# A graph network with recurrent windows and masked attention: a written-out work list for each engine, eight pooled PSUM banks, weights turned on the host, and two kinds of DVE work given to ScalarE

### Which function is being tuned?

```python
x = layernorm(x + L0(x, adj, ...))          # x: 128 batches x 128 nodes x 128 features
x = layernorm(x + L1(x, W, adj))

def L0(x, adj, Wg0, bg0, Wg1, bg1, Wih, Whh, bih, bhh):
    h = relu(einsum('ts,bsh->bth', adj, x @ Wg0 + bg0))
    h = relu(einsum('ts,bsh->bth', adj, h @ Wg1 + bg1))
    for p in range(1, 5):                   # windows of p nodes
        nw = T // p
        wins = h[:, :nw * p].reshape(B * nw, p, H)
        last = lstm_last(Wih[p-1], Whh[p-1], bih[p-1], bhh[p-1], wins)   # p LSTM steps, last hidden state
        h = h.at[:, arange(nw) * p + (p - 1)].set(last)
    return h

def L1(h, W, adj):                          # 4 heads of 32
    q, k, v = split(h @ W)
    attn = softmax(q @ k.T / sqrt(32) + where(adj == 0, -inf, 0))
    return attn @ v
```

### Which lines change?

- The table of start times is gone. Each engine has its own list of pieces, written out for all 8 groups, so the order may differ by engine and by group. A cell's pieces are listed one by one (`c` one gate's matmuls or activation, `a` `f` `d` cell arithmetic, `n` tanh, `u` hidden, `i` high cast, `j` low part), where before one step's DVE cell arithmetic and then one step's end were each a fixed block.
- All 8 PSUM banks form one pool. The PE list gives each piece its bank (`/3`), and PE waits until the piece that last held that bank is read out.
- The host turns the LSTM weights and biases; the 32 PE transposes that did it at the start are gone. The small loads have semaphores of their own, and the first activations are loaded on two queues.
- The high cast of the hidden state goes from DVE to ACT, for all sizes (256, 336, 512).
- The last normalisation (`result`) goes from DVE to ACT as a scale and an offset; POOL makes the offset with one more small operation for a quad.

The first words of the lists, and the code that carries it (letters are pieces, the first digit is the group, A to V are the 22 recurrent units):

```diff
-GATE_BANKS = 3
-MIX_BANKS = 2
+BANKS = 8
+HI_BY_ACT = (256, 336, 512)
+ORDER = {
+    "PE": """
+        0g00/0 0g10/1 0g01/2 0g11/3 0g02/4 0g12/5 0g03/6 0g13/7 0cA0/0 0g20/1 0cA2/2 0g30/3 0cA3/4 0g21/5 0g31/6
...
+    "ACT": """
+        0w00 0g01 0g11 0w01 0g03 0g13 0w11 0w02 0cA0 0w12 0cA2 0w03 0cA3 0g21 0nA 0g31 0w13 0iA 0cB0 0x 0cB2
...
+    "DVE": """
+        0g00 0g10 0w00 0P 0g02 0g12 0w01 0l0 0l1 0w11 0w02 0g20 0w12 0aA 0g30 0w03 0uA 0g22 0w13 0jA 0g32 0z 0aB
...
+def bank_emptied(*item):
+
+    last = BEFORE[item]
+    if last is None:
+        return None
...
+    return sem, after(sem, *last)
...
+        def run(engine, pieces):
+            for g, kind, *at in SEQUENCE[engine]:
+                pieces[kind](g, *at)
...
+            def bank_free(*item):
+
+                emptied = bank_emptied(*item)
+                if emptied:
+                    pe.wait_ge(S[emptied[0]], emptied[1])
...
-                for c in range(4):
-                    mm = pe.transpose(ps_gate[:, n % GATE_BANKS, c * P:(c + 1) * P], w_raw[:, 4 * n + c, :], ident[:])
...
+            def gate_mm(g, u, i):
+                p, t, c = UNITS[u][:3]
+                if i == I_:
+                    if p == 1:
+                        pe.wait_ge(S["graph_lo"], after("graph_lo", g, "l", u))
+                    else:
+
+                        pe.wait_ge(S["hidden_lo"], after("hidden_lo", g, "j", unit_before(u)))
...
+                bank_free(g, "c", u, i)
...
+            def hidden_high(g, u):
+
+                if UNITS[u][0] == 1 and g > 0:
+                    act.wait_ge(S["turned_mm"], after("turned_mm", g - 1, "o", u))
+                act.wait_ge(S["hidden_done"], after("hidden_done", g, "u", u))
+                act.activation(halves(u)[0], dense(hidden, u), ACT.Copy).then_inc(S["hidden_hi_act"], 1)
...
+            def normalise_result(g, q):
+                last = quad_before(g, q, 2)
+                if last:
+                    act.wait_ge(out_stored[q % 2], 16 * (g * (NQ // 2) + q // 2))
+                act.wait_ge(S["offset_done2"], after("offset_done2", g, "B", q))
+                for b in range(QB):
+                    r, at = q * QB + b, (q % 2) * QB + b
+                    ins = act.activation(result[:, at, :], z[:, at, :], ACT.Identity, bias=offset[:, r:r + 1],
+                                         scale=rstd[:, 1, r:r + 1])
+                ins.then_inc(S["out_done"], 1)
...
-                dve.tensor_copy(hi, dense(hidden[:, c, :], s)).then_inc(S["hidden_hi"], 1)
-                dve.wait_ge(S["hidden_hi"], after("hidden_hi", (c, s), g))
-                dve.tensor_tensor(lo, dense(hidden[:, c, :], s), hi, ALU.subtract).then_inc(S["hidden_lo"], 1)
...
+            def hidden_low(g, u):
+                hi, lo = halves(u)
+                dve.wait_ge(*hidden_hi(g, u))
+                dve.tensor_tensor(lo, dense(hidden, u), hi, ALU.subtract).then_inc(S["hidden_lo"], 1)
...
+    for name in ("L0_gnn_Wih", "L0_gnn_Whh"):
+        laid[name] = laid[name].transpose(0, 2, 1)
```

More of the change, by code:

```diff
@@ L45 @@
 VW = HD + 1
-GATE_BANKS = 3
-MIX_BANKS = 2
+BANKS = 8
 I_, F_, G_, O_ = range(4)
[L51 to L104, removed]
[4 rows of a table removed]
[L109 to L131, removed]
-}
@@ L135, in pieces_of @@
[L135 to L160, removed]
@@ L163, in plan @@
[L163 to L201, removed]
-    if END in kinds and TAIL in kinds:
-        assert at[TAIL, ("norm1", 0)] > at[END, ("mix", NQ - 1, 1)]
-        assert all(at[TAIL, ("mix", q, 0)] > at[END, ("out", q + 2)] for q in range(2))
-    return order
@@ L298 @@
-EARLY = {_sem: sum(kind == TAIL and _sem in dict(signals(piece)) for kind, piece in CLOSING[:_CELL_END])
-         for _sem in ("mix_mm", "score_mm", "expo_mm")}
-def bank_of(sem, banks, key, g):
-    n = order_of(sem, g).index(key)
-    if not isinstance(g, int) or g < NG - 1 or n < EARLY[sem]:
-        return n % banks, n - banks
-    turn, extra = n - EARLY[sem], 1
-    place = turn % (banks + extra)
-    if turn < extra:
-        return banks, None
-    if turn < banks + extra:
-        return (EARLY[sem] + place - extra) % banks, EARLY[sem] + place - extra - banks
-    return (banks if place < extra else (EARLY[sem] + place - extra) % banks), n - banks - extra
+UNITS = [(1, 0, b // CB, b % CB, QB, T) for b in range(0, GB, QB)]
@@ new lines, with gates_of, unit_before @@
+UNITS += [(p, t, c, 0, CB, T // p) for p in range(2, MAX_SKIP + 1) for t in range(p) for c in range(CHAINS)]
+LAST = [len(UNITS) - CHAINS + c for c in range(CHAINS)]
+HI_BY_ACT = (256, 336, 512)
+OUT_DONE = "out_done"
+def gates_of(u):
+    return (I_, G_, O_) if UNITS[u][1] == 0 else (I_, G_, F_, O_)
+def unit_before(u):
+    p, t, c = UNITS[u][:3]
+    if p == 1:
+        return u - 1 if u % 2 else LAST[c]
+    return NQ - 1 - (CHAINS - 1 - c) * (NQ // CHAINS) if (p, t) == (2, 0) else u - CHAINS
@@ new lines, in words @@
+def words(engine):
+    for word in ORDER[engine].split():
+        item, _, bank = word.partition("/")
+        at = tuple(ord(x) - ord("A") if x.isupper() else int(x) for x in item[2:])
+        yield (int(item[0]), item[1], *at), bank
+SEQUENCE = {engine: [item for item, _ in words(engine)] for engine in ORDER}
+BANK = {item: int(bank) for item, bank in words("PE")}
+SIGNALS = {
+    "PE": {"g": ["graph_mm"], "c": ["gate_mm"], "o": ["turned_mm"], "t": ["mix_mm"], "q": ["mix_mm"], "k": ["mix_mm"],
+           "v": ["mix_mm"], "s": ["score_mm"], "h": ["mix_mm"], "e": ["expo_mm"], "m": ["mix_mm"]},
+    "ACT": {"g": ["graph_h"], "c": ["gate_act"], "n": ["tanh_done"], "i": ["hidden_hi_act"], "t": ["hi_done"],
+            "q": ["hi_done"], "k": ["hi_done"], "v": ["hi_done"], "e": ["expo_done"], "r": ["out_done"], "w": ["w_hi_done"],
+            "x": ["wqkv_hi_done"]},
+    "DVE": {"g": ["graph_u"], "l": ["graph_lo"], "a": ["input_done"], "f": ["forget_done"], "d": ["cell_done"],
+            "u": ["hidden_done"], "i": ["hidden_hi_dve"], "j": ["hidden_lo"], "y": ["y_done"], "b": ["stats_done1"],
+            "B": ["stats_done2"], "r": ["out_done_dve"], "x": ["x1_done"], "t": ["mix_evac"], "q": ["mix_evac"], "k": ["mix_evac"],
+            "v": ["mix_evac"], "s": ["max_done"], "p": ["shift_hi", "shift_lo"], "h": ["mix_evac"],
+            "m": ["recip_done", "mix_evac"], "w": ["w_lo_done"], "z": ["wqkv_lo_done"], "P": ["bias_sum", "bias_done"], "M": []},
+    "POOL": {"b": [n + "1" for n in ("pair_done", "half_done", "square_done", "eps_done", "rstd_done")],
+             "B": [n + "2" for n in ("pair_done", "half_done", "square_done", "eps_done", "rstd_done", "offset_done")],
+             "e": ["prob_lo_done"], "m": ["z_done"]},
+}
@@ new lines, with after @@
+COUNT = {}
+for _engine, _pieces in SIGNALS.items():
+    for _item in SEQUENCE[_engine]:
+        for _sem in _pieces[_item[1]]:
+            _counts = COUNT.setdefault(_sem, {})
+            _counts[_item] = len(_counts) + 1
+def after(sem, *item):
+    return COUNT[sem][item]
+EMPTIED = {"c": "gate_act", "o": "y_done", "s": "max_done", "e": "expo_done", "t": "mix_evac", "q": "mix_evac",
+           "k": "mix_evac", "v": "mix_evac", "h": "mix_evac", "m": "mix_evac"}
+BEFORE = {}
+_held = {}
+for _item in SEQUENCE["PE"]:
+    BEFORE[_item] = _held.get(BANK[_item])
+    _held[BANK[_item]] = _item
@@ new lines, in bank_emptied, with quad_before @@
+def bank_emptied(*item):
+    last = BEFORE[item]
+    if last is None:
+        return None
+    g, kind, at = last[0], last[1], last[2:]
+    if kind == "g":
+        q, k = at
+        sem, last = (("graph_u", last), ("graph_h", last), ("graph_u", last), ("graph_lo", (g, "l", q)))[k]
+    elif kind == "o":
+        sem, last = "y_done", (g, "y", *at)
+    else:
+        sem = EMPTIED[kind]
+    return sem, after(sem, *last)
+def quad_before(g, q, back):
+    n = g * NQ + q - back
+    return (n // NQ, n % NQ) if n >= 0 else None
@@ L490, in build, with bank, size, chain @@
-        SMALL = 9
+        def bank(*item):
+            return ps[:, BANK[item], :]
+        def size(u):
+            return UNITS[u][4] * UNITS[u][5]
+        def chain(u):
+            return UNITS[u][2]
+        def dense(buf, u):
+            return buf[:, chain(u), 0:size(u)].rearrange("p (w b) -> p w b", b=UNITS[u][4])
+        def halves(u):
+            p, t, c = UNITS[u][:3]
+            if t == p - 1:
+                return columns(state_hi, u), columns(state_lo, u)
+            return dense(run_hi, u), dense(run_lo, u)
@@ L506, in _ @@
[L506 to L512 removed]
+            sp.dma_start(wg[:, 0, :], wg0).then_inc(wg_in[0], 16)
@@ L514, in _ @@
+            sp.dma_start(x_in[:, 2, :, :], xt_quads[0, 2]).then_inc(x_in_done[2], 16)
+            for p in range(1, MAX_SKIP):
+                for i in range(2):
+                    load_weights(sp, i, p)
+            sp.dma_start(wqkv_sb[:], wqkv).then_inc(wqkv_in, 16)
+            sp.dma_start(adj_sb[:], adj).then_inc(adj_in, 16)
             for q in range(NQ):
```

(170 more changed lines are left out.)

774 lines of the change are left out of this document (406 added, 368 removed), and 4 rows, old and new, of the table PACE.

### What does the profiler show before the change?

The page is one execution under the profiler, slowest core; times in us unless marked ns, Lnnn a source line. Parts: engine busy times, 40 slices in busy tenths (PEclk is TensorE's granted clock), DMA queues, the critical chain, the costliest instruction groups (busy, mean ns, idle before and its releaser), DMA issues.

```text
span 1113.8 us, 21315 instructions
## 1 busy us (share of the span) xinstructions
PE 903.5 (81%) x7889; PEld 640.7 (58%) x7889; DVE 914.3 (82%) x2030; ACT 592.4 (53%) x1130; POOL 383.4 (34%) x781
## 2 busy tenths in 40 slices
PE   5899899878988798887898789977998879875653
PEld 4657556755566556664576556765566635554332
DVE  3777897889888988889988998879888889888545
ACT  2766665537655475455655376544764556552311
POOL 3000401563026700465015630357004660266146
PEclk9999999989999899999999899999999989996765
DMA  7100132003210123002220123101220013100311
GB/s 197 34 19 1 46 78 69 12 22 87 76 37 21 57 76 77 11 12 66 76 68 12 35 79 80 29 21 38 77 57 12 11 48 89 37 21 20 80 35 39
DMA packets 88852, 54.68 MB, mean 49 GB/s; under 512 B 10000, under 2 KB 88752, under 8 KB 88752
## 3 DMA queue, kind: packets, MB, share of 16 engines
q1 hardware_dynamic: 86640, 52.28, 17.6%
q10 hardware_dynamic: 2112, 1.05, 0.3%
HBM read 19.48 MB, written 8.39 MB: 25 GB/s over the span
## 4 chain that ended last, share of the span: by engine, by line
DVE 36%; PE 33%; SPq 9%; POOL 8%; ACT 6%; issue 6%; DMA 2%; POOLq 0%; DVEq 0%
SPq L541 8%; DVE hidden L970 5%; PE ps_gate L707 4%; PE ps_gate L709 4%; PE ps_gate L708 4%; PE ps_gate L712 3%; PE ps_gate L714 3%; DVE stats L999 3%; PE ps_gate L713 3%; DVE result L1016 3%; DVE state_hi L978 3%; DVE row_max L1037 2%; DVE cell L951 2%; DVE run_lo L980 2%; POOL prob_lo L612 2%
## 5 line engine op out<-in xcount | busy, mean ns | idle before, releaser
L869 ACT ACTIVATE gate<-ps_gate,bias_half 128x512 f32<-128x512 f32 (+2 forms) x448 | 251.7, 562 | 173.6 <-PE ps_gate L714 117.9
L612 POOL TENSOR_TENSOR prob_lo<-prob_t 128x512 f16<-128x512 f32 x128 | 138.4, 1088 | 443.4 <-ACT prob_t L895 443.2
L707 PE MATMUL ps_gate<-state_hi,w_hi 128*128 128x256 f16 (+2 forms) x528 | 166.6, 316 | 7.7 <-DVE run_lo L980 5.9
L709 PE MATMUL ps_gate<-state_lo,w_hi 128*128 128x256 f16 (+2 forms) x528 | 166.4, 315 | 0.0
L708 PE MATMUL ps_gate<-state_hi,w_lo 128*128 128x256 f16 (+2 forms) x528 | 166.4, 315 | 0.0
L877 ACT ACTIVATE tanh_c<-cell 128x256 f32<-128x256 f32 (+2 forms) x176 | 89.9, 511 | 104.8 <-DVE cell L962 57.7
L970 DVE SCALAR_TENSOR_TENSOR hidden<-gate,tanh_c 128x256 f32<-128x256 f32 (+2 forms) x176 | 103.3, 587 | 33.4 <-ACT tanh_c L877 31.9
L712 PE MATMUL ps_gate<-run_hi,w_hi 128*128 128x256 f16 (+2 forms) x384 | 120.3, 313 | 0.0
L713 PE MATMUL ps_gate<-run_hi,w_lo 128*128 128x256 f16 (+2 forms) x384 | 119.8, 312 | 0.0
L714 PE MATMUL ps_gate<-run_lo,w_hi 128*128 128x256 f16 (+2 forms) x384 | 119.5, 311 | 0.0
L869 ACT ACTIVATE gate<-ps_gate,bias 128x256 f32<-128x256 f32 (+2 forms) x176 | 100.4, 571 | 33.4 <-PE ps_gate L714 32.3
(11 more groups left out here) (167 smaller groups left out, 2335.0 us busy)
## 6 DMA issues: line engine op xcount, KB each, us to landing
y<-in_x SPq DMA_DIRECT2D x32, 256.0 KB, 3.0
query_stack<-query_hi SPq DMA_DIRECT2D x128, 64.0 KB, 2.1
key_stack<-key_hi SPq DMA_DIRECT2D x128, 64.0 KB, 2.1
out<-result SPq DMA_DIRECT2D x32, 256.0 KB, 2.3
x_in<-in_x_t SPq DMA_DIRECT2D x28, 256.0 KB, 3.1
query_stack<-query_lo SPq DMA_DIRECT2D x64, 64.0 KB, 2.1
key_stack<-key_lo SPq DMA_DIRECT2D x64, 64.0 KB, 2.1
x_in<-in_x_t ACTq DMA_DIRECT2D x4, 256.0 KB, 5.5
```

Of the source, the lines that this page charges most:

```text
L612: pool.tensor_tensor(prob_lo[:, b, :, :], prob_t[:, b, :, :], prob_hi[:, b, :, :], ALU.subtract).then_inc(S["prob_lo_done"], 1)
L707: pe.matmul(o, w_hi[:, w, :], columns(src_hi, c, s), start=True, stop=False)
L709: mm = pe.matmul(o, w_hi[:, w, :], columns(src_lo, c, s), start=False, stop=t == 0)
L869: act.activation(gate[:, c, i, 0:n], gate_bank(g, c, s, i), ACT.Tanh, bias=bc[:, w:w + 1], scale=scale).then_inc(S["gate_act"], 1)
```

### What were the times without the change?

| | before |
|---|---|
| median of 3 runs | 1117.21 us |
| the profiled execution, its own time | 1115.65 us |
| its span | 1113.8 us |
| PE busy (TensorE matmul) | 903.5 us, 81% |
| DVE busy | 914.3 us, 82% |
| ACT busy | 592.4 us, 53% |
| POOL busy | 383.4 us, 34% |
| mean granted TensorE clock | 0.933 of full |

### What happened to the run time?

The edit saved 6.2% of the run time.

| | before | after |
|---|---|---|
| median | 1116.62 us (4 runs) | 1047.66 us (4 runs, 1042.31 to 1049.21) |
| ratio, 95% interval | | 0.9379 [0.9334, 0.9424] |
| span of the profiled execution | 1113.8 us | 1046.0 us |
| PE busy | 903.5 us, 81% | 888.4 us, 85% |
| DVE busy | 914.3 us, 82% | 775.9 us, 74% |

The kernel is 6.2% faster, 69 us; 1033 us was forecast, with 985 to 1075 us as the range.

A forecast was written before the change was run, and what follows sets the result against it. It took PE and DVE, alternating in one dependent chain, to bound the kernel, with PE the bound after the change. Terms: 1117 - 60 - 12 - 8 = 1037 us, leaned to 1033, 8 times in 10 between 985 and 1075.

The forecast's parts named there:

- the middle: From 45 to 1000 us: the stretch was to shrink from 955 to about 895 us, 60 us less.
- The step on what bounds the kernel: From 45 to 1000 us: PE and DVE alternate in one chain; with DVE relieved, PE bounds at 90 to 92% busy.
- A cast on ACT is no faster, the gain is less queueing: Recurrent chain: moved casts do not shorten it, at most 89.9 us on ACT against 43.3 + 36.8 on DVE; queueing falls.
- The 8 us at the end: Last 54 us, a chain through POOL: the result on ACT was to take perhaps 8 us out.
- The 12 us for the opening: Start: waiting only for first weights and activations saves about 8 us, no transposes some 4 more.
- leaned 4 us lower for the order: Whole kernel: the forecast went from the sum of 1037 us to 1033 for the order by group.

### Why was the prediction right in the middle, and where its terms were wrong?

The main cause of the gain is that the recurrent stage's high casts (the high half of each new hidden state, which the low part and then the next step's matmuls wait for) left DVE, in an order that PE could use. With only the casts put back on DVE, in the order and banks of the kernel after, the kernel took 1088.24 us instead of 1047.66: 40 of the 69 us. With the results of the last normalisation put back as well it took 1100.02 us, another 12 us. The new order and the pooled banks with all of that work still on DVE gave 18 us together with the opening.

Step by step from the other side, the old order and split banks kept at first (ratios to the kernel before, each difference times 1117 us):

| kernel | ratio | step |
|---|---|---|
| only the opening new | 0.9991 | -1 us |
| and cast and result on ACT, low part one piece later | 0.9707 | -32 us |
| and eight pooled banks | 0.9554 | -17 us |
| and the new order (the kernel after) | 0.9379 | -20 us |

**The step on what bounds the kernel was right.** The forecast said that PE and DVE take turns in one chain, both near 86% busy, and that with DVE relieved PE would become the bound at 90 to 92% of the middle. Over three whole groups PE went from 85% to 91%, and a group from 130 to 117 us. The step failed in its reach: it put the 91% on the whole stretch from 45 us on, but the first and last groups have fewer stages to interleave, and over seven groups a group went from 129 to 119 us only. From 45 to 960 us PE of the kernel after is busy for 808.58 of 915 us, 88%.

**"A cast on ACT is no faster, the gain is less queueing" was right, and in the new order it explains why the casts count for more than the results.** They took 89.0 us on ACT and 80.1 us on DVE. What they cost on DVE was a place in a full queue just ahead of the low part, the one thing the next matmuls wait for. With the casts on DVE PE waited 56.9 us for low parts, without them 24.4, and this 32 us is most of the 40. The results, 52.4 us of DVE work, were worth 12 us, as fits that no recurrent step waits for one. So 80 us in the chain gave 40 us, and 52 us beside it gave 12. That is in line with the Trainium skill, "Perfetto Trace Analysis", section "Optimizing Scalar/DVE Operations": work that either engine can do may be given to ScalarE when DVE is saturated, even where DVE would be the faster. Here both kinds of work gained by the move, and a microsecond in the chain was worth about twice one beside it.

In the old order the moves worked otherwise. PE waited 5.7 us for the low parts of running steps with the casts on DVE and 19.5 us with them on ACT. The 32 us went with shorter attention waits (for the row maxima 43.3 to 32.2 us, for POOL's `prob_lo` 32.3 to 12.4) and with 15 us less of PE's own busy time. So the shorter wait for low parts is shown for the new order alone; it is the new order with the casts still on DVE that makes this wait long (45.3 us).

**The forecast did not price order and banks apart from the moves.** It said only that they could make the 91% possible. In the table they carry 37 us and the moves 32; put in first, with the work still on DVE, order, banks and opening gave 18 us, and the moves then 52. The two need each other. The old order with the moves stops at 1083.65 us. Pooled banks take 17 us off: with split banks PE waited 32.2 us for the maxima that empty the only score bank, and with pooled banks not at all. But the waits for `prob_lo` and for the exponents' load grew by 35 us at the same time, so how the 17 us come about is only in part shown. The new order takes another 20 us off, and about half of it lies at the end, as the next point shows.

**The 8 us at the end came, but not from the result on ACT: that this term came out is luck.** From the last piece of the recurrent stage (the last `y`) to the end the kernel before took 1113.8 - 1022.0 = 91.8 us and the kernel after 1046.0 - 963.5 = 82.5 us. The old order with the result on ACT and pooled banks took 91.7 us, and the new order with the result back on DVE 80.9 us. In the old order the end took 93.0 us before the moves and 92.4 after. So it is the order. The timeline's `y` rows of the kernel before, and then of the kernel after, show how:

```profile
1017.66 0.67 DVE L986 SCALAR_TENSOR_TENSOR y<-ps_graph,y 128x512 f32<-128x512 f32 x1
...
1021.28 0.69 DVE L986 SCALAR_TENSOR_TENSOR y<-ps_gate,y 128x512 f32<-128x512 f32 x1 [0.16 <-PE ps_gate L733]
```

```profile
946.56 1.28 DVE L1009 SCALAR_TENSOR_TENSOR y<-ps,y 128x512 f32<-128x512 f32 x2
962.24 1.28 DVE L1009 SCALAR_TENSOR_TENSOR y<-ps,y 128x512 f32<-128x512 f32 x2
```

Before, the four quads leave the recurrent stage within 4 us; after, the first chain's two quads leave 16 us ahead of the other two, and their projections are done while the second chain still runs.

**The 12 us for the opening (8 for PE's earlier start, 4 for the transposes) depend on the order, which the forecast left out.** With the old order and the old banks the new opening was worth 1 us, [0.9972, 1.0011]. In the kernel after, PE held back from 4.47 to 16.51 us cost 10 us. The kernel before began at 12.07 us, 7.6 us later than the kernel after and not 12, so the earlier start is worth less than these 10 us, in proportion some 6 us, an estimate. What the transposes were worth in the new order no run shows. The trace shows a lead of 4 us for group 0 in the old order, lost in the groups that follow. Which wait eats it was not isolated; the two profiles differ by 8 us over the middle, of the order of the spread of single runs.

**The miss of 15 us** (1033 against 1048) lies ahead of the last group's attention. From the start to the last piece of the recurrent stage the time fell from 1022.0 to 963.5 us, 58.5 us, where opening and middle together had been put at 72, and the forecast then leaned 4 us lower for the order. The end gave 9 us where 8 were forecast. With 6 to 10 us for the opening that leaves some 48 to 52 us for the middle against 60: the middle is the term that was most mis-sized. PE now waits longest for the attention's stacks, 48.3 + 18.7 = 67.0 us (of that 14.1 us in the last group). The new order makes this wait: it is 5 to 6 us in the four kernels with the old order and 59 to 69 us in the four with the new one. These are chains of 24 transfers for two quads, issued one after another by one queue at 0.60 us each. The forecast did not name this wait, no run took it away, and the queue's share of the chain that ended last went from 9% to 15%. The chain of the kernel after, shares by engine (SPq is that queue):

```profile
PE 31%; DVE 25%; SPq 15%; POOL 15%; ACT 6%; issue 5%; DMA 3%; DVEq 0%; ACTq 0%; POOLq 0%
```

One limit of the reading: the orders were not rewritten for each variant. An order made for casts on DVE might lose less than 40 us.

### What carries over to other kernels?

Price work moved off a busy engine by whether the next stage waits for it, and not by its length alone: in the new order 80 us ahead of the awaited low part gave 40 us, and 52 us that nobody in the chain waits for gave 12, though the casts were slower on their new engine. A fixed order and fixed banks each cap such a move, so run them apart: over the same kernel the moves gave 32 us, the moves and pooled banks 49, both with an order written for them 68, and banks and order without the moves 18 with the opening. The same move can pay through different waits in different orders, so read PE's waits again in each. An earlier start pays only if the order behind it can use it: a start 12 us earlier gave 10 us in the new order, and one 6.7 us earlier, with the transposes gone, gave 1 us in the old.

### What did the runs show of the hardware?

A normalisation on DVE that overlapped GpSimd's `prob_lo` took more than twice its time. This is the timeline of the kernel after, then of the kernel before:

```profile
501.82 1.04 POOL L640 TENSOR_TENSOR prob_lo<-prob_t 128x512 f16<-128x512 f32 x1
501.89 2.61 DVE L1033 TENSOR_SCALAR x<-y,minus_mean,rstd 128x128 f32<-128x128 f32 x4 [0.62 <-POOL z L649]
...
503.38 1.04 POOL L640 TENSOR_TENSOR prob_lo<-prob_t 128x512 f16<-128x512 f32 x1 [0.53 <-ACT prob_t L896]
```

```profile
855.21 2.03 POOL L612 TENSOR_TENSOR prob_lo<-prob_t 128x512 f16<-128x512 f32 x2
855.26 2.57 DVE L1016 TENSOR_SCALAR result<-z,mean,rstd 128x128 f32<-128x128 f32 x4 [0.45 <-POOL rstd L605]
```

Four of these took 2.61 and 2.57 us beside `prob_lo`; in the kernel before, at a moment when GpSimd worked on four columns only, four took 1.11 us. In the kernel before it was the last normalisation (`result`) that met GpSimd's work, with a mean of 470 ns, while the first (`x`) had 340. In the kernel after the first meets it: its single ones span 331 to 1133 ns with a median of 341, and the mean is 432 ns. The mean of `x` is 340 to 346 ns in all four kernels with the old order, and 432 to 466 ns in the four with the new one. The Trainium skill, "GPSIMD Engine Reference", section "Specifications", says that GpSimd's SBUF interfaces are shared with VectorE, with contention for DVE instructions in a 2-port perf mode or with two SBUF inputs. The lengths agree with a shared interface; no run shows in which mode this normalisation ran, and no run took GpSimd's work away. An order thus also decides what meets what: the first normalisation takes 12 us more of DVE's time in the kernel after.

Starting PE early and then letting it wait lowered its clock. With 3.75 us of matmuls from 5.4 us on and then 2.76 us of idle time, the granted clock was 0.66 over the 5 us from 12 us on, against 1.00 from 12 to 28 us in the kernel whose PE began at 12 us. The kernel after does the same: 3.75 us of matmuls, 2.53 us of idle time, and a granted clock of 0.50 (1.2 GHz) from 13 to 15 us. With PE held back to 16.51 us in that kernel there is no such idle time, and the clock is 1.00 over the first 32 us. The time lost is small: the sixteen matmuls that fall into the slow stretch of the kernel after took 3.15 us, and sixteen of the same line took 2.02 us in the kernel with the late start. The very first sixteen matmuls took 3.75 us in each of these three kernels, where the same line took 2.02 us later on in the old order, although the clock's record reads 1.00 there; so they too ran at about half the pace. The Trainium skill, "TensorE: Matmul & The Clock Gate", section "What's actually happening", calls the throttled level the default that activity releases; the trace agrees in the slow first matmuls, and in that the clock fell after the idle time and was back at 1.00 from 17 us.
